# A gated cross-attention block: written-out instruction lists for the first nine steps and the last twelve

## The chip, the cores and the metric

The kernel runs on one core of one Trainium2 chip. The metric is the device time of one execution in microseconds (us), here the median of three runs. The profile is of one further execution with its own time.

## The reference

The input is x of 32 sequences by 64 tokens by 128 features, and a context of the same shape. In float32 the reference computes

```
n  = layernorm(x)
x1 = x + tanh(g_xattn) * cross_attention(n, ctx, mask)     # 16 heads of 8 features
h  = layernorm(layernorm(x1))                              # the second with gain and bias
q, k, v = h @ Wq, h @ Wk, h @ Wv                           # 16 heads of 64 features
q, k = l2norm(q) * q_scale, l2norm(k) * k_scale
a  = softmax(causal(10 * q @ k^T)) @ v @ Wo
h2 = layernorm(a)                                          # with gain and bias
gate = softmax(h2 @ gate_w + gate_b)                       # 8 experts
moe  = sum over e of gate_e * (gelu(h2 @ w1_e + b1_e) @ w2_e + b2_e)
out = x1 + tanh(g_ffn) * layernorm(moe)                    # with gain and bias
```

All eight experts (128 to 512 to 128 features) are computed for every token.

## The kernel before, in words

The tokens are cut into 16 tiles of 128 rows, two sequences each. Four tiles make a group of 512 tokens for the expert mixture.

Each of the five engines has its own list of instructions, executed in order; waits on semaphores join the lists. A semaphore named for a product (x_masked, b_scored, ...) counts the tiles for which it is made.

**Attention.** A software pipeline runs over steps t = 0 to 29. In each engine a function `body(t)` (POOL L405, ScalarE L551, DVE L756, PE L1049) holds each operation once, with a lag: `has(t, 5)` means that the operation works on tile t - 5 in step t. The order inside `body` is written by hand and is the same in all steps. The stages of a tile are, in short:

- x stage: normalize the row tile (x_normed), turn it (x_turned), project it (x_projected), mask queries and keys per head (xq_m, xk_m on POOL), score (x_scored), add the mask (x_masked, DVE), maximum (x_maxed, DVE), subtract (x_shifted, POOL), exponential (x_exped, ScalarE), sum and reciprocal (DVE), scale (x_probs, POOL L445), turn the probabilities through PSUM (ps_t), weight the values, project out (x_out), add to x (x1_made).
- a stage: normalize x1 (a_n, POOL), turn, scale, split in a high and a low part (a_high, a_low on POOL), project q, k and v (`project`, six matmuls of 512 columns each, L984 to L986), squares of q and k on ScalarE, their sums on DVE (L781, L846), the norms applied by DVE (L797, L852), turning of q and k, the scale on POOL (L436).
- b stage: b_scored (PE, L1155), the causal mask and maximum (DVE L786, L789), b_shifted (POOL L460), b_exped (ScalarE L655), b_summed (DVE), b_probs (POOL L430), turned, weighted, copied (b_attended), out-projection (PE L1120), normalized, turned, scaled; then the gate logits and the split h_hi, h_lo.

Three PSUM pairs of banks are shared: ps_s (scores and weighted sums), ps_t (turned matrices and v), ps_q (q and k). The buffers x_sh and b_sh hold one tile each.

**Weights.** fp32r products of a split value are three matmuls (high by high, low by high, high by low). ScalarE copies the high parts (`high`, L530); POOL subtracts the low part of Wq, Wk and Wv (L390), DVE that of w1 and w2 in eight quarters (`low`, L723), two in each of the steps 18 to 21. SP loads the tiles three ahead (`reload`) and the weights between them.

**Mixture.** For each group 32 chunks of 128 hidden features: `hidden(g, k)` (three matmuls), gelu on ScalarE (L548), the high part by DVE (L732, even chunks) or ScalarE (L539, odd), the low part by DVE (`rest`, L740), `second(g, k)` (three matmuls into ps_q). After four chunks DVE weighs the expert's result by the gate (`weigh`, L753) and adds it (`accumulate`). The ring of hidden buffers has four places. Chunks 0 to 7 of group 0 stand at fixed places inside `body` of the steps 21 to 29 (`if t == 21: hidden(0, 0)` and so on); chunks 8 to 31 and the groups 1 to 3 are in `experts`, where `second` comes three chunks behind `hidden`. `keep_bias(g)` on POOL (L403) adds a bias to x1 of one group, in the steps 18, 19, 20 and behind the last step.

## Time and profile before

| | |
|---|---|
| median of three runs | 512.11 us (511.43 to 514.59) |
| the profiled execution | 511.68 us, its span 509.9 us |
| busy: PE, DVE, ScalarE, POOL | 454.0, 411.0, 367.3, 272.8 us |
| mean granted TensorE clock | 0.98 |
| moved by DMA | 20.38 MB |

The span reaches from the first to the last instruction; the rest of the execution's time lies around it. Matmuls are pipelined and their ends are modelled, so consecutive ones overlap in the rows. In a row, "idle before" names what released the engine from its wait.

### The profile page before, as it was taken

The page shows a single profiled execution, that of the slowest core. Times are in us where ns is not written, and L with a number is a line of the kernel's source. Part 1 is how long each engine was busy: PE and PEld are TensorE (multiplying, and loading weights), DVE is VectorE, ACT ScalarE, POOL GpSimd, SP SyncE. Part 2 cuts the span into 40 slices and gives each one's busy share as a digit, 9 for nine tenths or more (in the row PEclk, how much of TensorE's full clock was granted, in tenths as well). Part 3 has the DMA queues.
Part 4 walks back from the last instruction along what each step waited for, and adds up shares of the span by engine and source line. Part 5 has one row for each costly group of instructions (what it writes and reads, how often), then busy time and mean ns, then how long its engine had stood idle before and what let it go on. Part 6 is the DMA issues. An engine that isn't in the chain of part 4 may idle for free.

```text
span 509.9 us, 12541 instructions
## 1 busy us (share of the span) xinstructions
PE 454.0 (89%) x4807; PEld 371.6 (73%) x4807; DVE 411.0 (81%) x711; ACT 367.3 (72%) x658; POOL 272.8 (53%) x273
## 2 busy tenths in 40 slices
PE   3467879999999999999988776899999999999995
PEld 2245657788887888888876665688888888888884
DVE  0727888888899888888888766688889988988996
ACT  2626798888888888788876564666767776776764
POOL 4587798789989999899988654440000000000000
PEclk9868999999999999999999998999999999999999
DMA  4593000000000000000000000050200500230030
GB/s 94 188 304 73 5 17 18 17 3 17 17 19 12 8 17 18 3 3 3 1 3 3 2 3 1 4 164 1 104 3 0 187 0 0 58 127 0 0 82 21
DMA packets 24616, 20.38 MB, mean 40 GB/s; under 512 B 6923, under 2 KB 19014, under 8 KB 24566
## 3 DMA queue, kind: packets, MB, share of 16 engines
q1 hardware_dynamic: 24150, 19.48, 13.0%
q8 instruction: 35, 0.57, 0.5%
q0 software_dynamic: 128, 0.20, 0.3%
q14 instruction: 15, 0.12, 0.1%
q10 hardware_dynamic: 288, 0.00, 0.0%
HBM read 18.56 MB, written 1.11 MB: 39 GB/s over the span
## 4 chain that ended last, share of the span: by engine, by line
PE 53%; POOL 15%; ACT 13%; DVE 13%; issue 3%; SPq 2%; DMA 0%; DVEq 0%; POOLq 0%; ACTq 0%
PE ps_q L984 7%; PE ps_q L986 7%; PE ps_q L985 7%; POOL b_sh L460 5%; PE ps_t L1034 5%; PE ps_y L1120 5%; DVE b_mx L789 4%; DVE b_sh L786 3%; DVE a_ss L781 3%; PE ps_t L984 3%; PE ps_t L986 3%; PE ps_s L984 3%; PE ps_t L985 3%; PE ps_s L986 3%; PE ps_s L985 3%
## 5 line engine op out<-in xcount | busy, mean ns | idle before, releaser
L740 DVE TENSOR_TENSOR hid_lo<-hid,hid_hi 128x512 fp32r<-128x512 f32 x128 | 87.9, 691 | 17.1 <-ACT hid_hi L539 14.8
L512 POOL TENSOR_TENSOR y_v<-y_mv,eps 128x4 f32<-128x4 f32 x3 | 0.6, 201 | 128.0 <-DVE y_mv L908 128.0
L548 ACT ACTIVATE hid<-ps_s,cols 128x512 f32<-128x512 f32 x62 | 42.7, 689 | 23.2 <-PE ps_s L986 23.0
L548 ACT ACTIVATE hid<-ps_t,cols 128x512 f32<-128x512 f32 x62 | 42.6, 688 | 20.2 <-PE ps_t L986 20.2
L984 PE MATMUL ps_q<-hid_hi,w_hi 128*128 128x512 f32 x128 | 50.7, 396 | 0.1
L986 PE MATMUL ps_q<-hid_hi,w_lo 128*128 128x512 f32 x128 | 50.7, 396 | 0.0
L985 PE MATMUL ps_q<-hid_lo,w_hi 128*128 128x512 f32 x128 | 50.5, 395 | 0.0
L460 POOL TENSOR_TENSOR b_sh<-b_sh,b_mx 128x1024 f32<-128x1024 f32 x16 | 30.5, 1906 | 26.3 <-DVE b_mx L789 26.3
L539 ACT CAST hid_hi<-hid 128x512 fp32r<-128x512 f32 x64 | 39.8, 622 | 6.0 <-ACT hid L548 0.7
L1120 PE MATMUL ps_y<-wo_s,b_aT 128*128 128x128 f32 x256 | 33.3, 285 | 6.8 <-ACT b_aT L686 6.1
L1120 PEld LDWEIGHTS ps_y<-wo_s,b_aT 128*128 128x128 f32 x256 | 31.2, 199 | 8.7 <-issue 7.5
L1034 PE MATMUL ps_t<-cst,a_qk 128*128 128x128 f32 x256 | 33.6, 274 | 3.4 <-DVE a_qk L852 3.3
L430 POOL TENSOR_TENSOR b_sh<-b_sh,b_rs 128x1024 f32<-128x1024 f32 x16 | 30.5, 1903 | 4.9 <-DVE b_rs L849 4.9
L1034 PEld LDWEIGHTS ps_t<-cst,a_qk 128*128 128x128 f32 x256 | 28.3, 141 | 5.3 <-ACT a_qT L571 3.9
L409 POOL TENSOR_TENSOR x_sh<-x_sh,x_mx 128x1024 f32<-128x1024 f32 x16 | 30.5, 1906 | 2.8 <-DVE x_mx L828 2.8
L732 DVE CAST hid_hi<-hid 128x512 fp32r<-128x512 f32 x64 | 28.0, 437 | 3.5 <-ACT hid L548 3.0
L984 PE MATMUL ps_q<-wqkv_hi,a_hi 128*128 128x512 f32 x64 | 28.6, 447 | 2.4 <-DVE a_qk L797 1.9
L436 POOL TENSOR_TENSOR a_qT<-a_qT,qk_scale 128x1024 f32<-128x1024 f32 x16 | 30.4, 1899 | 0.7 <-ACT a_qT L571 0.7
L445 POOL TENSOR_TENSOR x_sh<-x_sh,x_rs 128x1024 f32<-128x1024 f32 x16 | 30.5, 1904 | 0.2 <-DVE x_rs L879 0.2
L852 DVE TENSOR_TENSOR a_qk<-ps_q,a_r 128x1024 f32<-128x1024 f32 x16 | 19.6, 1225 | 13.5 <-ACT a_r L566 13.5
L781 DVE TENSOR_REDUCE a_ss<-a_sq 128x16 f32<-128x1024 f32 x16 | 19.5, 1220 | 11.5 <-ACT a_sq L598 11.5
L655 ACT ACTIVATE b_sh<-b_sh 128x1024 f32<-128x1024 f32 x16 | 16.9, 1059 | 16.3 <-POOL b_sh L460 16.3
(217 smaller groups left out, 1408.3 us busy)
## 6 DMA issues: line engine op xcount, KB each, us to landing
gate_rows<-gates_dram SPq DMA_DIRECT2D x32, 256.0 KB, 5.0
w_whole<-in_L_ffn_w_dram SPq DMA_DIRECT2D x8, 512.0 KB, 6.8
x_in<-in_x_dram SPq DMA_DIRECT2D x16, 64.0 KB, 2.0
c_in<-in_ctx_dram SPq DMA_DIRECT2D x16, 64.0 KB, 2.0
m_in<-in_mask_BxSxS_if_dram SPq DMA_DIRECT2D x32, 32.0 KB, 2.1
out_dram<-y_all SPq DMA_DIRECT2D x3, 256.0 KB, 2.5
wqkv_whole<-in_L_ffn_Wq_dram SPq DMA_DIRECT2D x1, 512.0 KB, 3.9
wqkv_whole<-in_L_ffn_Wk_dram SPq DMA_DIRECT2D x1, 512.0 KB, 4.5
```

What stands on the lines that cost most here:

```text
L409: pool.tensor_tensor(x_sh[:, :, :], x_sh[:, :, :], x_mx[:, :].unsqueeze(2).to_broadcast([P, 2 * C, S]), ALU.subtract).then_inc(s["x_shifte ...
L430: pool.tensor_tensor(b_pn[:, :, :], b_p[:, :, :], b_rs[:, :].unsqueeze(2).to_broadcast([P, 2 * C, S]), ALU.mult).then_inc(s["b_probs"], 1)
L460: pool.tensor_tensor(b_sh[:, :, :], b_sh[:, :, :], b_mx[:, :].unsqueeze(2).to_broadcast([P, 2 * C, S]), ALU.subtract).then_inc(s["b_shifte ...
L539: act.copy(hid_hi[:, k % RING, :], hid[:, k % RING, :]).then_inc(hi_act, 1)
L548: act.activation(hid[:, k % RING, :], hid_bank(g, k), ACT.Gelu_apprx_tanh, bias=cols[:, ROW_B1 + k:ROW_B1 + k + 1]).then_inc(hid_done, 1)
L740: dve.tensor_tensor(hid_lo[:, k % RING, :], hid[:, k % RING, :], hid_hi[:, k % RING, :].bitcast(F32), ALU.subtract).then_inc(lo_done, 1)
L781: dve.tensor_reduce(a_ss[:, 0, :], a_sq[:, :, :], AX_X, ALU.add).then_inc(s["q_sumsq"], 1)
L984: pe.matmul(o, l_hi, r_hi, start=start, stop=False)
L985: pe.matmul(o, l_hi, r_lo, start=False, stop=False)
L986: return pe.matmul(o, l_lo, r_hi, start=False, stop=stop)
L1034: last = pe.transpose(ps_t[:, c // 4, (c % 4) * P:(c % 4 + 1) * P], of(c), ident)
L1120: last = pe.matmul(ps_y[:, 0:D], b_aT[:, c, :, :].rearrange("p b q -> p (b q)"), wo_s[:, c, :], start=(c == 0), stop=(c == C - 1))
```

## The change

The operations of each engine's `body` become functions (`do_x_turned(i)`, ...) that take the tile. The steps 0 to 8 and the steps 18 to 29 are no longer calls of `body` but lists written out one call at a time, each engine with its own order; `body(t)` with the old order is called for t = 9 to 17 alone. At the end of step 8 and of step 17 each engine has made the same set of operations as before. Further:

- Tile 1's cross-attention scores go to b_sh instead of x_sh, tile 0's k to ps_t instead of ps_q.
- Waits are added where an order is no longer given by the loop (`early`, and the conditions on i).
- The first loads: the identity alone, then tile 0 of the context, then the three small weights, then the rest of the constants.
- Chunks 0 to 15 of the first group are in the lists, and `experts` starts at chunk 16. The quarters of w1 and w2 are subtracted by DVE at other places: three of each in the list, the last ones behind chunks 17 and 21.
- POOL runs keep_bias 0 to 3 behind all other work; the reciprocal deviation of tile 14 is made there like that of tile 15 (`deviate`).

The core of the diff:

```diff
+        def x_buffer(tile):
+            return b_sh if tile == 1 else x_sh
+        def k_bank(tile):
+            return ps_t if tile == 0 else ps_q
...
-            sp.dma_start(cst[:, :], consts).then_inc(cst_in, 16)
+            sp.dma_start(ident, consts[:, C_ID:C_ID + P]).then_inc(cst_in, 16)
+            sp.dma_start(c_in[:, 0, :], c_t[0:P]).then_inc(cst_in, 16)
...
+            sp.dma_start(cst[:, P:C_END], consts[:, P:C_END]).then_inc(bqk_in, 16)
...
+            def do_b_maxed(i):                       # DVE
+                if i == 0:
+                    done(dve, "x_probs_turned", 2)
+                if i > 10:
+                    done(dve, "b_probs_turned", i)
...
# POOL, the front of the list
+            do_x_normed(0)
+            do_mask_bias(0)
...
+            keep_x(0)
+            do_x_shifted(0)
+            do_xq_masked(1)
+            do_xk_masked(1)
+            do_x_normed(2)
+            keep_x(1)
+            do_x_probs(0)
+            do_mask_bias(2)
+            do_x_shifted(1)
+            low(wqkv_lo, wqkv, wqkv_hi, slice(0, 1), wqkv_high, 1, wqkv_low)
+            do_a_normed(0)
+            do_x_normed(3)
+            do_a_low(0)
+            do_x_probs(1)
...
# ScalarE, the front
+            do_xn_copied(2)
+            high(w1_hi, w1_whole, quarter(0), w1_in[0], w1_high)
+            do_x_probs_copied(0)
+            do_x_attended(0)
...
# PE, the drain
+            for t in range(9, 18):
                 body(t)
+            do_g_projected(10)
+            do_x_out(14)
+            do_k_projected(13)
+            do_b_weighted(11)
+            do_v_projected(12)
...
+            do_x_probs_turned(15)
+            do_x_weighted(15)
+            do_k_projected(14)
+            do_x_out(15)
+            do_v_projected(13)
+            do_g_projected(11)
+            do_b_weighted(12)
+            do_q_turned(14)
...
+            do_b_scored(15)
+            do_b_probs_turned(14)
+            do_g_turned(7)
+            do_b_turned(13)
+            do_b_weighted(14)
+            do_g_projected(13)
+            do_v_projected(15)
+            hidden(0, 0)
+            hidden(0, 1)
+            do_b_out(14)
+            do_b_probs_turned(15)
+            hidden(0, 2)
+            do_b_turned(14)
+            do_b_weighted(15)
+            do_g_projected(14)
+            hidden(0, 3)
+            do_b_out(15)
+            hidden(0, 4)
+            hidden(0, 5)
+            hidden(0, 6)
+            do_b_turned(15)
+            hidden(0, 7)
+            do_g_projected(15)
+            second(0, 0, True)
+            do_g_turned(11)
+            second(0, 1, True)
+            hidden(0, 8)
+            second(0, 2, True)
+            second(0, 3, True)
+            hidden(0, 9)
+            second(0, 4, True)
...
+            ge(pe, out_done, 1)
+            second(0, 8, True)
...
# DVE, the drain
+            do_k_sumsq(14)
+            do_g_biased(11)
+            low(w2_lo, w2_whole, w2_hi, quarter(0), w2_high, 1, w2_low)
+            do_k_normed(14)
+            do_g_maxed(11)
+            do_b_summed(13)
...
+            do_b_maxed(14)
+            do_q_normed(15)
+            low(w1_lo, w1_whole, w1_hi, quarter(0), w1_high, 1, w1_low)
...
+            do_b_maxed(15)
+            do_g_sum_inv(11)
+            do_g_biased(13)
+            low(w2_lo, w2_whole, w2_hi, quarter(1), w2_high, 2, w2_low)
+            do_b_summed(15)
+            do_b_sum_inv(15)
+            low(w1_lo, w1_whole, w1_hi, quarter(1), w1_high, 2, w1_low)
+            do_b_stats(14)
...
+            round_dve(0, 0, True)
+            rest(0, 0)
+            do_g_biased(14)
+            low(w1_lo, w1_whole, w1_hi, quarter(2), w1_high, 3, w1_low)
...
+            weigh(0, 0, True)
+            low(w2_lo, w2_whole, w2_hi, quarter(2), w2_high, 3, w2_low)
...
-                for k in range(8 if first else 0, NK):
+                for k in range(16 if first else 0, NK):
...
+                    if first and k == 17:
+                        low(w1_lo, w1_whole, w1_hi, quarter(3), w1_high, 4, w1_low)
+                    if first and k == 21:
+                        low(w2_lo, w2_whole, w2_hi, quarter(3), w2_high, 4, w2_low)
# POOL, the end
+            do_h_high(15)
+            do_g_done(15)
+            keep_bias(0)
+            keep_bias(1)
+            keep_bias(2)
+            do_h_low(15)
             keep_bias(3)
```

## Rows read from the trace of the kernel before

**Rows 1.** The page, busy time, share of the span and instructions of each engine.

```profile
PE 454.0 (89%) x4807; PEld 371.6 (73%) x4807; DVE 411.0 (81%) x711; ACT 367.3 (72%) x658; POOL 272.8 (53%) x273
```

**Rows 2.** Busy time by stage: stretch, length, engines with instructions, PEclk, DMA share, GB/s.

```profile
0.00:20.00 20.00, 9.01 (x35) 6.25 (x35) 5.73 (x20) 9.00 (x20) 8.51 (x17) 1.00 0.58 155
20.00:56.00 36.00, 20.66 (x156) 15.00 (x156) 20.04 (x33) 20.28 (x41) 29.71 (x29) 0.76 0.53 148
56.00:108.00 52.00, 46.22 (x716) 37.90 (x720) 43.76 (x67) 44.06 (x82) 44.26 (x41) 1.00 0.05 14
108.00:257.00 149.00, 145.40 (x2284) 123.18 (x2275) 131.25 (x211) 124.41 (x247) 135.81 (x139) 1.00 0.04 10
257.00:304.70 47.70, 39.43 (x652) 32.45 (x649) 37.38 (x51) 32.14 (x55) 34.18 (x30) 1.00 0.01 2
304.70:332.45 27.75, 21.27 (x223) 17.21 (x224) 17.68 (x30) 14.94 (x26) 12.29 (x13) 0.94 0.04 9
332.45:498.00 165.55, 165.55 (x726) 134.82 (x725) 147.75 (x286) 117.21 (x179) 8.01 (x9) 1.00 0.17 55
```

**Rows 3.** The same by 2 us (PE, PEld, DVE, ACT, POOL; PEclk near the end).

```profile
22.00:24.00 2.00, 0.00 (x0) 0.00 (x0) 1.45 (x3) 1.85 (x3) 1.76 (x3) 0.50 0.10 28
```

**Rows 4.** Timeline of POOL, 20 to 61 us: start, duration, operation, idle before.

```profile
25.95 1.90 POOL L445 TENSOR_TENSOR x_sh<-x_sh,x_rs 128x1024 f32<-128x1024 f32 x1
...
41.42 1.90 POOL L445 TENSOR_TENSOR x_sh<-x_sh,x_rs 128x1024 f32<-128x1024 f32 x1
...
60.63 1.91 POOL L460 TENSOR_TENSOR b_sh<-b_sh,b_mx 128x1024 f32<-128x1024 f32 x1 [2.23 <-DVE b_mx L789]
```

**Rows 5.** The loads of w1 and w2, issue and time to landing.

```profile
L334 SPq DMA_DIRECT2D w_whole<-in_L_ffn_w_dram x4: 469/470/597, 24.9 to 26.5; - x4
...
DMA to landing us min/median/max: 4.3/6.8/8.8
```

**Rows 6.** Timeline of PE, 257 to 333 us.

```profile
292.98 0.50 PE L984 MATMUL ps_q<-wqkv_hi,a_hi 128*128 128x512 f32 x1 [1.94 <-DVE a_qk L797]
...
302.49 1.09 PE L1034 MATMUL ps_t<-cst,b_sh 128*128 128x128 f32 x8 [0.54 <-ACT a_kT L595]
303.51 1.16 PE L1155 MATMUL ps_s<-a_kT,a_qT 64*64 64x64 f32 x64
...
312.25 3.46 PE L1120 MATMUL ps_y<-wo_s,b_aT 128*128 128x128 f32 x16 [3.47 <-ACT b_aT L686]
...
322.01 2.05 PE L1120 MATMUL ps_y<-wo_s,b_aT 128*128 128x128 f32 x16 [0.72 <-DVE b_gl L820]
```

**Rows 7.** Timeline of DVE, 272 to 300 us.

```profile
278.43 1.75 DVE L723 TENSOR_TENSOR w_lo<-w_whole,w_hi 128x1024 fp32r<-128x1024 f32 x1
...
281.23 1.20 DVE L846 TENSOR_REDUCE a_ss<-a_sq 128x16 f32<-128x1024 f32 x1
...
297.12 1.20 DVE L846 TENSOR_REDUCE a_ss<-a_sq 128x16 f32<-128x1024 f32 x1
```

**Rows 8.** Groups of DVE, 257 to 333 us: count, busy us, mean ns, idle before.

```profile
L723 DVE TENSOR_TENSOR w_lo<-w_whole,w_hi 128x1024 fp32r<-128x1024 f32 x8 | 13.5, 1684 | 0.0
```

**Rows 9.** Groups of the mixture, 332.45 to 498 us.

```profile
L740 DVE TENSOR_TENSOR hid_lo<-hid,hid_hi 128x512 fp32r<-128x512 f32 x119 | 81.7, 690 | 15.6 <-ACT hid_hi L539 13.3
```

**Rows 10.** Timelines of DVE and POOL, 340 to 350 us.

```profile
342.94 1.52 DVE L732 CAST hid_hi<-hid 128x512 fp32r<-128x512 f32 x1
...
342.43 1.74 POOL L403 TENSOR_TENSOR x_all<-x_all,tg_b 128x512 f32<-128x512 f32 x1
```

**Rows 11.** Timeline of DVE, b_mx (L789) of tiles 1, 2, 4 and 12.

```profile
75.68 1.22 DVE L789 TENSOR_REDUCE b_mx<-b_sh 128x16 f32<-128x1024 f32 x1
...
93.07 1.22 DVE L789 TENSOR_REDUCE b_mx<-b_sh 128x16 f32<-128x1024 f32 x1
...
126.25 1.22 DVE L789 TENSOR_REDUCE b_mx<-b_sh 128x16 f32<-128x1024 f32 x1
...
257.19 1.22 DVE L789 TENSOR_REDUCE b_mx<-b_sh 128x16 f32<-128x1024 f32 x1
```

More of the change, by code:

```diff
@@ L250, in done, with early @@
                 eng.wait_ge(s[product], min(value, TILES))
+        def early(eng, product, value, tile):
+            if tile < 4:
+                done(eng, product, value)
+        def x_buffer(tile):
+            return b_sh if tile == 1 else x_sh
+        def k_bank(tile):
+            return ps_t if tile == 0 else ps_q
         def group_done(eng, product, value):
@@ L257, in landed @@
         def landed(eng, sems, tile, each=1):
-            eng.wait_ge(sems[tile % INB], 16 * each * (tile // INB + 1))
+            first = 1 if sems is cm_ins and tile % INB == 0 else 0
+            eng.wait_ge(sems[tile % INB], 16 * (each * (tile // INB + 1) - first))
         def places(t):
@@ L599, in body @@
[L599 to L600 removed]
+                    do_q_squared(t - 5)
                 if has(t, 7):
[L602 to L606 removed]
@@ L693, in _ @@
+            gelu(0, 10)
+            gelu(0, 11)
+            round_act(0, 9)
+            gelu(0, 12)
+            round_act(0, 11)
+            gelu(0, 13)
+            round_act(0, 13)
+            gelu(0, 14)
+            gelu(0, 15)
+            round_act(0, 15)
+            for k in range(16, NK):
                 gelu(0, k)
@@ L881, in _ @@
-            for t in range(TILES + LAGS - 1):
-                body(t)
-            round_dve(0, 4, True)
-            rest(0, 4)
-            rest(0, 5)
-            round_dve(0, 6, True)
-            rest(0, 6)
-            rest(0, 7)
-            weigh(0, 0, True)
             def accumulate(g, e, first):
@@ new lines, in _ @@
+            for t in range(9, 18):
+                body(t)
+            do_q_sumsq(14)
+            do_q_normed(14)
+            do_b_maxed(13)
+            do_x1_made(15)
+            do_a_moments(15)
+            do_k_sumsq(14)
[4 more added lines that the diff above has]
+            do_b_summed(13)
+            do_b_stats(12)
+            do_b_moments(12)
+            do_b_sum_inv(13)
@@ new lines, in do_q_turned, with do_b_out @@
+            def do_q_turned(i):
+                if i == 0:
+                    done(pe, "k_normed", 1)
+                done(pe, "v_copied", i)
+                transposes(lambda c: a_qk[:, 0, 2 * c:2 * c + 2, :].rearrange("p h d -> p (h d)")).then_inc(s["q_turned"], 1)
+            def do_b_out(i):
+                if i == 0:
+                    pe.wait_ge(small_in, 32)
+                done(pe, "g_biased", i)
+                done(pe, "b_attended", i + 1)
+                if 10 < i < 13:
+                    done(pe, "a_scaled", i + 4)
+                for c in range(C):
+                    last = pe.matmul(ps_y[:, 0:D], b_aT[:, c, :, :].rearrange("p b q -> p (b q)"), wo_s[:, c, :],
+                                     start=(c == 0), stop=(c == C - 1))
+                last.then_inc(s["b_out"], 1)
@@ new lines, in do_x_weighted @@
+            def do_x_weighted(i):
+                done(pe, "x_probs_copied", i + 1)
+                for b in range(2):
+                    for j in range(4):
+                        for h in range(2):
+                            last = pe.matmul(ps_x[32 * j:32 * (j + 1), b * S:(b + 1) * S],
+                                             xv_m[:, i % 2, b, h, 32 * j:32 * (j + 1)], x_pT[:, b, j, h, :],
+                                             start=(h == 0), stop=(h == 1))
+                last.then_inc(s["x_weighted"], 1)
@@ L1211, in _ @@
+            second(0, 10, True)
+            second(0, 11, True)
+            hidden(0, 15)
+            second(0, 12, True)
             LAG = 3
@@ L1219, in experts @@
             def experts(g, first):
-                for k in range(8 if first else 0, NK):
+                for k in range(16 if first else 0, NK):
                     hidden(g, k)
```

1514 lines of the change are left out of this document (1048 added, 466 removed).

## The prediction, made before the change was timed

> **What bounds the kernel now.** I read the table of busy time first. PE is busy 89% of the span [rows 1], and a busy PE says little until the stages are cut apart, so next comes the table of busy time by stage [rows 2]. The reader is to see three kinds of stage. In the nine middle steps (108 to 257 us) PE is busy 145.4 of 149 us, and in the mixture after 332.45 us it is busy all of 165.55 us: both are PE's, and the change leaves their code alone but for what it moves into the mixture. The rest is where PE waits: 11.0 us idle before 20 us, 15.3 us in 20 to 56, 5.8 us in 56 to 108, 8.3 us in 257 to 304.7 and 6.5 us in 304.7 to 332.45. Since PE's work is the same in both kernels, a gain is PE idle time, or slow PE time, that goes away; nothing else can move the end. Slow time is in the windows of 2 us: the granted clock is 0.50, 1.2 GHz, at 22 to 24 us, where PE issues nothing [rows 3], and its mean over 20 to 56 us is 0.76 [rows 2]. Once more it costs in the drain: the out-projection of tile 14 takes 3.46 us behind an idle of 3.47 us, that of tile 15 takes 2.05 us [rows 6], so 1.4 us.
>
> **The fill (tiles 0 to 8's first stages).** The steps' work up to the end of step 8 is the same set on every engine; only its order, a second score buffer (b_sh for tile 1), a second bank for tile 0's keys and the order of the first loads change. What orders the front is POOL: busy 29.7 of 36 us in 20 to 56 [rows 2], every large operation 1.90 us [rows 4]. I walked POOL's new list with the durations of the trace. The first attention's score product needs no longer wait behind the value mask and starts about 1.6 us earlier; tile 0's probabilities on POOL start near 23.5 us and not at 25.95 [rows 4], as they no longer stand behind a weight subtraction. Tile 1's, which had to wait for tile 0's buffer and started at 41.42, start near 36. But then POOL has all three weight subtractions, five row normalizations and four masks ahead of tile 0's second-attention work, and ScalarE has copies of w1 and w2 ahead of tile 0's key squares. By that walk the first b_shifted, at 60.63 us before [rows 4], comes near 59: I take a gain of 1 us at this point, with 6 us (all that POOL idles in 20 to 56, 36 less 29.7) as the upper bound and a loss of 2 as the lower. The lower bound has a mechanism: ScalarE's list now holds the copy of w1's first quarter in front of tile 0's probabilities (ready near 27.5). Landing took 4.3 to 8.8 us from the issue, which was at 24.9 us at the soonest [rows 5]; the issue itself hangs on the first x_biased, now some 5 us earlier. So by 25 to 29 us it has landed: cost 0 to 2 us, and behind it would stand everything of ScalarE. SP's queue gets one more load (the constants in two pieces) and the first context tile earlier, before the three first weights; w1 and w2 are issued earlier and still stand ahead of tile 5's inputs, which DVE wants only after tile 2's sums, near 40 us. I cost those moves at nothing; the cover is POOL's work.
>
> From 56 to 108 us PE works 46.2 of 52 us. That stretch loses at most its 5.8 us of idle time. POOL's idle in it is 7.7 us (52 less 44.3), so POOL allows it too. POOL waits 2.23 us for b_mx before its first b_shifted [rows 4], a wait of order, not of work. A written order that has the other tile's work ready can close most of it: I take 3.5 of 5.8. **Fill: 1 + 3.5 = 4.5 us**, bounds -2 and 12.
>
> **The nine middle steps.** Same bodies; three waits are added for tiles above 10 only, on events that stand earlier in PE's own list or were met long before. Cost 0, covered by order; PE idles 3.6 us in 149 [rows 2], so no gain either.
>
> **The drain up to tile 15's scores.** The b_scored of tile 15 starts at 303.51 and ends at 304.7 [rows 6]. Between 257 and there PE idles 8.3 of 47.7 us; the largest wait is 1.94 us for q_normed [rows 6]. What the new lists do: (a) PE projects k for tile 14 ahead of v (saves 1.6 us of place), and DVE sums k's squares of tile 14 at once, not behind a weight subtraction and b_sum (278.43 to 281.23) [rows 7]; one subtraction stays before k_normed. Together some 2 us. (b) The turned probabilities of the tile before no longer stand ahead of b_scored for tiles 14 and 15: 1.0 us each [rows 6]. (c) Two of the four subtractions that stood before tile 15's scores go behind them; the sum of squares at 297.12 can start at about 296.7, when ScalarE has squared: 0.4 us [rows 7]. (d) 0.3 us of smaller waits. Sum 2 + 2 + 0.4 + 0.3 = 4.7 us, so b_scored(15) ends at 304.7 - 4.7 = 300.0, of which 1.3 us is work put later (1.0 us of turned probabilities and 0.3 us of turned gates, which PE still has to do). Bounds: 0, and 9.6 (8.3 idle plus that 1.3).
>
> **The drain's tail.** From 304.7 to 332.45, where PE begins its ninth chunk, is 27.75 us, of which 6.5 idle and 1.4 slow: 19.9 us of work. After the change it is 21.2 us of work with the 1.3 us put later. PE gets v of tile 15, two chunks and the out-projection of tile 14 while tile 15's softmax runs. My walk, with T the end of b_scored(15): b_attended(14) T+4.5, out-projection of 14 T+6.4 at full clock, probabilities of tile 15 ready T+9.1, its weighting T+11.3, its out-projection T+13.5 (17.3 us behind T before: 322.01 less 304.7) [rows 6], first product of the second matrices T+19.5, nine chunks and four products done T+22.5. So 27.75 - 22.5 = 5.3 us; it leaves 1.3 us of idle time. Bounds 0 and 6.6. Behind it gate rows must be there for weigh(0, 0), some 5 us behind the turned gates, as before; PE's new wait for it stands before its ninth product and I cost it at nothing: DVE is there first.
>
> **What is given back in the mixture.** DVE is the second limit there: 147.75 of 165.55 us busy [rows 2]; before its hid_lo it idles 15.6 us over 119 chunks [rows 9], 0.13 us a chunk. The change puts on it, from chunk 16 on, two weight subtractions that were in the drain. The eight took 1.68 us each, 13.5 in all [rows 8], the shortest seen 1.2. And POOL's keep_bias 0 to 2 move from steps 18 to 20 to beside these chunks. The one that stood there before took 1.74 us on POOL and stretched a 0.42 us cast of DVE to 1.52 [rows 10]: 1.1 us for DVE each. DVE gets 2 x 1.2 + 3 x 1.1 = 5.7 us late, catches up 0.13 a chunk, and PE has about 2 us of reserve: a chunk's product comes three chunks, 4.2 us, after its first product (165.55 / 119 = 1.39 us a chunk), and the subtraction takes 0.69 of it [rows 9], gelu and cast ahead of it about as much each. So 0 to 3.7 us; I take the middle, 2.
>
> The Trainium skill ("SBUF — State Buffer", SBUF: two separate sides) speaks against this part: the port pair shared by the two engines is an exclusive lock, and the loser waits for the whole instruction, which the stretched pair of [rows 10] bears out. By the rule each keep_bias costs up to its own 1.28 us, and the two subtractions collide as well; then the given-back time would be its upper bound 3.7 and the run 501.3.
>
> **Sum.** 4.5 + 4.7 - 1.3 + (27.75 - 22.5 + 1.3) - 2 = 4.5 + 4.7 + 5.3 - 2 = 12.5 us. The profiled execution took 511.68 (span 509.9 and 1.8 around it): 499.2. The median of the three runs is 512.11, 0.4 above it: **499.6 us**. A difference under about 1% (5.1 us) can't be told from no change by a measurement of this kernel; its runs spread 511.43 to 514.59.
>
> **Rivals.** *Both ends pack tight* (0.18): the written order closes nearly all idle time behind 20 us. For it: POOL and PE both have room in both ends, and a fuller PE from 20 us on would also shorten the half-clock stretch. Against: tile 0 and tile 15 are chains, nothing hides them. Fill 8, drain 14, less 1: 512.1 - 21 = 491.
>
> *The ends gain little* (0.21): DVE and POOL get in each other's way in tile 15's tail and over chunks 8 to 24, and the front of the fill is late. The lows of 1.68 against 1.2 us [rows 8] and the stretched cast speak for it. Fill 1, drain 8, given back 3.7: 5.3, so 506.8; up to 509 with a fill at its lower bound.
>
> *Slower* (0.06): the middle steps settle in a worse step time. They go at 16.4 us a step (b_mx of tile 4 at 126.25, of tile 12 at 257.19: 130.9 / 8) [rows 11]; the loop inherits another offset between the engines from the list, and nine steps follow. In the fill one step took 17.4 us (75.68 to 93.07) [rows 11], so such offsets exist. It needs (12.5 + 5.1) / 9 = 2.0 us a step to end slower by 1%; at 2.3 us it gives 499.6 + 20.7 = 520. Against it: PE is 98% busy there, and a bound engine brings lists back to its pace.
>
> **Chances and range.** The forecast, 494 to 504, has 0.55. Faster by over 1%: 0.55 + 0.18 + half of 0.21 = 0.83; within 1%: the other half and a third of 0.06, 0.13; slower 0.04. The range goes from 489 (the tight rival with 2 us more) to 507.5 (the small gain): left out are about 0.05 below and 0.12 above.
>
> **What would show it.** The step time of b_mx in the middle stays 16.4 us; b_mx of tile 4, at 126.25 before [rows 11], starts near 121.7; b_scored(15) ends 9 us earlier than 304.7; no out-projection over 2.1 us in the drain; DVE reaches chunk 24 late, with PE gaps of at most 2 us in all. It is wrong if PE waits for a weight copy of ScalarE before 40 us, if the middle steps' pace changes, or if PE's gaps past chunk 16 sum to over 4 us.

## The result: 0.9% slower, where 2.4% faster was forecast

After the change the kernel takes 516.57 us, the median of 13 runs (515.61 to 520.53), against 512.11 (511.43 to 515.04) for before on the same chip: a ratio of 1.0093, 95% interval 1.0072 to 1.0114 (ratios here are formed from all executions, so they differ a little from the ratio of the medians). The forecast was 499.6 us with a range of 489 to 507.5. The sign was wrong.

The profiled execution of after took 520.53 us (span 518.7), 4 us over its median: the executions of one kernel fall into groups of time, most with a mean granted clock of their own (after: 515.6 to 516.0 us at 0.990, 516.6 at 0.97, 518.2 to 518.5 at 0.983, 520.0 to 520.5 at 0.958 to 0.974). This trace is one of the highest group, so its differences are taken apart first and weighed against the median later.

The page of after, busy time by engine, beside [rows 1]:

```profile
PE 465.2 (90%) x4807; PEld 380.2 (73%) x4807; DVE 410.9 (79%) x711; ACT 368.9 (71%) x656; POOL 272.8 (53%) x275
```

PE has the same number of instructions and 11 us more of busy time: slow PE time. The table by stage, cut near the places of [rows 2]; 0 to 20 and 82 to 117 us, both at a clock of 1.00, are left out (stretch, length, PE, PEld, DVE, ACT, POOL, granted clock, DMA share, GB/s):

```profile
20.00:56.00 36.00, 25.32 (x156) 18.76 (x156) 17.77 (x30) 23.85 (x46) 29.95 (x29) 0.91 0.51 147
56.00:82.00 26.00, 19.16 (x236) 15.08 (x237) 17.12 (x25) 16.13 (x32) 16.81 (x16) 0.80 0.06 16
117.00:264.00 147.00, 143.86 (x2248) 121.66 (x2244) 129.42 (x210) 122.83 (x243) 134.28 (x137) 1.00 0.04 10
264.00:311.50 47.50, 39.04 (x648) 32.47 (x647) 34.72 (x50) 31.58 (x54) 26.63 (x26) 1.00 0.01 2
311.50:340.00 28.50, 24.87 (x240) 20.27 (x241) 19.03 (x34) 18.26 (x28) 10.53 (x13) 0.94 0.13 35
340.00:506.00 166.00, 162.96 (x706) 131.83 (x705) 149.76 (x282) 114.06 (x174) 17.00 (x14) 0.99 0.16 50
```

The half-clock stretch that before has in 20 to 56 us is mostly gone there (0.91 against 0.76) and is found at 56 to 82 instead (0.80), and the mixture is no longer all PE (3.0 us idle in 166). To place a difference I use one event per tile, DVE's b_mx. Tiles 0, 1, 12, 13, 14 and 15 of after (timeline of DVE), to be held against [rows 11]:

```profile
59.50 1.22 DVE L1222 TENSOR_REDUCE b_mx<-b_sh 128x16 f32<-128x1024 f32 x1
81.88 1.22 DVE L1222 TENSOR_REDUCE b_mx<-b_sh 128x16 f32<-128x1024 f32 x1
...
264.03 1.22 DVE L1222 TENSOR_REDUCE b_mx<-b_sh 128x16 f32<-128x1024 f32 x1
282.94 1.22 DVE L1222 TENSOR_REDUCE b_mx<-b_sh 128x16 f32<-128x1024 f32 x1
297.44 1.22 DVE L1222 TENSOR_REDUCE b_mx<-b_sh 128x16 f32<-128x1024 f32 x1
312.52 1.22 DVE L1222 TENSOR_REDUCE b_mx<-b_sh 128x16 f32<-128x1024 f32 x1
```

Tile 0 is level with before (59.33); tile 1 is 6.2 us late (75.68 before), tile 12 is 6.84 late (257.19 before). The middle steps take 16.36 us in both kernels. So the traces' difference of 8.8 us (518.7 less 509.9) falls into three parts: **+6.84 in the fill**, all of it but 0.6 between tiles 0 and 1; **-3.2 in the drain**, for nine chunks and four products are done at 336.1, where 332.45 + 6.84 = 339.3 was due (before has eight chunks and five products done at 332.45, the same amount of work); **+5.15 behind that** (518.7 less 336.1 is 182.6; before 509.9 less 332.45 is 177.45).

What PE does on the way to the b_mx of tiles 0 and 1 (timeline of PE in after; in brackets the idle time ahead and what ended it):

```profile
49.70 0.47 PE L1779 MATMUL ps_y<-cst,a_n 128*128 128x128 f32 x1 [3.08 <-POOL a_n L524]
50.02 1.97 PE L1714 MATMUL ps_t<-cst,a_qk 128*128 128x128 f32 x8
...
62.31 2.08 PE L1886 MATMUL ps_s<-xk_m,xq_m 64*128 64x256 f32 x8
...
72.30 0.45 PE L1862 MATMUL ps_x<-cst,x_n 128*128 128x128 f32 x1 [2.56 <-issue]
73.47 1.94 PE L1714 MATMUL ps_t<-cst,a_qk 128*128 128x128 f32 x8 [0.51 <-DVE a_qk L1293]
```

Eight transposes take 1.04 to 1.09 us at full clock and 1.94 to 1.97 here: PE idles for 2.6 to 3.1 us and then works at half clock. The first of these stretches (48 to 56 us) stands ahead of b_scored(0), on the chain of tile 0; the others (62 to 66 and 72 to 80 us) on that of tile 1. And POOL, at the place where the forecast's walk ended (its timeline; beside [rows 4]):

```profile
62.24 0.80 POOL L518 TENSOR_SCALAR x_n<-x_in,x_mv,x_ln 128x128 f32<-128x128 f32 x1 [3.89 <-ACT x_ln L818]
...
63.42 1.90 POOL L487 TENSOR_TENSOR b_sh<-b_sh,b_mx 128x1024 f32<-128x1024 f32 x1
```

b_shifted(0) begins at 63.42, not near 59: b_mx is ready at 60.7, but x_normed(5) and keep_x(4) stand ahead of it, and x_normed(5) waits for x_rstd(5), which stands behind two w2 copies, three more copies and q_rnorm(1) in ScalarE's list.

In the mixture, DVE in after:

```profile
350.30 1.78 DVE L1185 TENSOR_TENSOR y_T<-y_T,e_out 128x512 f32<-128x512 f32 x1
352.01 1.77 DVE L1160 TENSOR_TENSOR hid_lo<-hid,hid_hi 128x512 fp32r<-128x512 f32 x1
353.70 2.30 DVE L1143 TENSOR_TENSOR w_lo<-w_whole,w_hi 128x1024 fp32r<-128x1024 f32 x1
```

POOL's three keep_bias and the PE behind them:

```profile
349.71 5.21 POOL L418 TENSOR_TENSOR x_all<-x_all,tg_b 128x512 f32<-128x512 f32 x3
...
358.33 0.50 PE L1664 MATMUL ps_q<-hid_hi,w_hi 128*128 128x512 f32 x1 [2.84 <-DVE hid_lo L1160]
```

The three DVE operations take 0.68, 0.69 and 1.21 us alone. They lose 3.3 us, PE waits 2.84 for a hid_lo behind them, and its clock is then 0.74 at 358 to 360 us and 0.50 at 360 to 362.

### The profile page after: what moved, and what is told of

The parts are those of the page before. It is cut to its first block, busy times and chain, and to the rows that moved or that the text cites. A ratio compares the mean times of both kernels' runs of the same rounds, so it can differ in the third digit from the quotient of the medians.

```text
span 518.7 us, 12583 instructions
## 1 busy us (share of the span) xinstructions
PE 465.2 (90%) x4807; PEld 380.2 (73%) x4807; DVE 410.9 (79%) x711; ACT 368.9 (71%) x656; POOL 272.8 (53%) x275
## 4 chain that ended last, share of the span: by engine, by line
PE 62%; POOL 13%; DVE 10%; ACT 9%; issue 3%; SPq 2%; DMA 0%; DVEq 0%; POOLq 0%; ACTq 0%
PE ps_t L1714 8%; PE ps_q L1664 8%; PE ps_q L1666 7%; PE ps_q L1665 7%; PE ps_y L1809 4%; PE ps_t L1664 4%; PE ps_t L1665 3%; PE ps_t L1666 3%; POOL b_sh L487 3%; PE ps_s L1664 3%; PE ps_s L1666 3%; PE ps_s L1665 2%; DVE b_mx L1222 2%; DVE b_sh L1219 2%; POOL a_n L524 2%
## 5 line engine op out<-in xcount | busy, mean ns | idle before, releaser
L1160 DVE TENSOR_TENSOR hid_lo<-hid,hid_hi 128x512 fp32r<-128x512 f32 x128 | 89.6, 706 | 14.4 <-ACT hid_hi L718 12.1
L1714 PE MATMUL ps_t<-cst,a_qk 128*128 128x128 f32 x256 | 35.8, 286 | 3.2 <-ACT a_v L840 2.5
L1209 DVE TENSOR_REDUCE a_ss<-a_sq 128x16 f32<-128x1024 f32 x16 | 19.5, 1220 | 20.8 <-ACT a_sq L777 20.8
L1714 PEld LDWEIGHTS ps_t<-cst,a_qk 128*128 128x128 f32 x256 | 30.1, 148 | 5.6 <-ACT a_v L840 1.7
L1809 PE MATMUL ps_y<-wo_s,b_aT 128*128 128x128 f32 x256 | 31.6, 277 | 2.0 <-ACT b_aT L866 1.2
L1809 PEld LDWEIGHTS ps_y<-wo_s,b_aT 128*128 128x128 f32 x256 | 29.9, 191 | 2.8 <-issue 2.7
L1664 PEld LDWEIGHTS ps_q<-hid_hi,w_hi 128*128 128x128 f32 x128 | 24.2, 189 | 9.6 <-DVE hid_lo L1160 4.6
L431 POOL TENSOR_TENSOR x_sh<-x_sh,x_mx 128x1024 f32<-128x1024 f32 x15 | 28.6, 1903 | 1.8 <-DVE x_mx L1273 1.7
L466 POOL TENSOR_TENSOR x_sh<-x_sh,x_rs 128x1024 f32<-128x1024 f32 x15 | 28.5, 1901 | 1.0 <-DVE x_rs L1327 0.8
L1666 PEld LDWEIGHTS ps_q<-hid_hi,w_lo 128*128 128x128 f32 x128 | 24.2, 189 | 5.7
## 6 DMA issues: line engine op xcount, KB each, us to landing
w_whole<-in_L_ffn_w_dram SPq DMA_DIRECT2D x8, 512.0 KB, 6.2
wqkv_whole<-in_L_ffn_Wq_dram SPq DMA_DIRECT2D x1, 512.0 KB, 4.0
wqkv_whole<-in_L_ffn_Wk_dram SPq DMA_DIRECT2D x1, 512.0 KB, 4.7
```

What stands on the lines that cost most here:

```text
L431: pool.tensor_tensor(x_buffer(i)[:, :, :], x_buffer(i)[:, :, :], x_mx[:, :].unsqueeze(2).to_broadcast([P, 2 * C, S]), ALU.subtract).then_i ...
L1160: dve.tensor_tensor(hid_lo[:, k % RING, :], hid[:, k % RING, :], hid_hi[:, k % RING, :].bitcast(F32), ALU.subtract).then_inc(lo_done, 1)
L1664: pe.matmul(o, l_hi, r_hi, start=start, stop=False)
L1666: return pe.matmul(o, l_lo, r_hi, start=False, stop=stop)
L1714: last = pe.transpose(ps_t[:, c // 4, (c % 4) * P:(c % 4 + 1) * P], of(c), ident)
L1809: last = pe.matmul(ps_y[:, 0:D], b_aT[:, c, :, :].rearrange("p b q -> p (b q)"), wo_s[:, c, :], start=(c == 0), stop=(c == C - 1))
```

## The experiments

Each run was timed beside before on one chip, and its ratio is against that; the chips differ from run to run, and before's median on them is 512.0 to 512.8 us. "From tile 12" is the span less the start of b_mx of tile 12: 252.7 us for before, 254.7 for after. It sets the fill's part off from the rest.

**1 and 2: undo one half each.** First, steps 0 to 17 and the loads of before, with the new lists behind them:

```
-            do_x_normed(0) ... (the written fill) ... for t in range(9, 18): body(t)
+            for t in range(18): body(t)          # body, loads of before
             do_x_shifted(14) ... (drain's lists of after)
```

> The fill undone: the loop over steps 0 to 17 and the loads are those of before, the drain's and the mixture's lists those of after. Theory A (the written fill is what loses, 6.8 us in the traces, the drain's lists bring 3.2 us by chunk 9, and collisions in chunks 16 to 22 take 5.2 back): 512.1 - 3.2 + 5.2 = 514.1 us, 512.5 to 515.5, with the ninth chunk and fourth product done about 3 us earlier than before, counted from b_mx of tile 12. Rival B (the drain's lists gain the 10 us of the prediction when the fill doesn't disturb them): 502 to 506 us. Rival C (the fill costs nothing; the later mixture does all of it): 516 to 517 us.

Second, the other way round:

```
-            for t in range(9, 18): body(t) ... (drain's lists, sixteen chunks)
+            for t in range(9, TILES + LAGS - 1): body(t)   # body of before, eight chunks
```

> The drain undone: loads and first nine tiles as in after, from step 9 on the loop, its special steps and the mixture's start as in before. Theory A: only the fill's loss is left, 6.8 us if every execution has the slow TensorE stretches that the profiled one had (518.9 us), less where it hasn't: 514.5 to 519 us. Rival C (fill worth nothing): 512 us. The prediction's step on the fill (4.5 us gained) would give 507.6 us.

Measured: 515.68 us (ratio 1.0047, 1.0027 to 1.0067) for the first and 516.42 us (1.0076, 1.0047 to 1.0106) for the second. Either half alone makes the kernel slower. The first one's profiled execution (513.73 us) shows theory A's figures: tile 12 at 257.33, level with before, and 254.6 us from tile 12, so the new drain with its mixture loses 1.9 us net. Its median lies 0.2 us over the range stated for A and under that for C, and rival B, the forecast's own 10 us for the drain, is out by 10 us. In the second tile 12 comes at 260.48, 3.3 us late. The medians don't add (3.5 and 4.2, both together 4.5 us); executions of one kernel differ by as much, and nothing further was tried on it. They differ in the fill too: the same written fill brings tile 12 3.3 us late here, 5.7 in the third run's trace and 6.8 in after's.

**3: the collisions in the mixture.** The four keep_bias go where POOL idles:

```
+            keep_bias(0)
             do_b_shifted(13)
...
             do_b_probs(13)
+            keep_bias(1)
...
+            keep_bias(2)
+            keep_bias(3)
             do_b_shifted(15)
```

> After, with the four keep_bias (1.74 us each) out of chunks 16 to 21 of the mixture and in GpSimd's idle places of the drain: ahead of b_shifted(13), behind b_probs(13), two ahead of b_shifted(15). Theory A (GpSimd and VectorE slow each other there: hid_lo 1.77 instead of 0.69, y_T 1.78 instead of 0.68, then TensorE waits 2.84 us and falls to half clock): 516.6 - 5 = 511.6 us, 510.5 to 513.5. Rival D (the VectorE queue would be late there anyway, from the two weight copies at chunks 17 and 21): at most 1.5 us less, 515 to 516.6 us.

Measured 513.15 us (0.9998, 0.9971 to 1.0026), against 516.57 for after. DVE beside the same chunks in this kernel:

```profile
347.49 0.69 DVE L1160 TENSOR_TENSOR hid_lo<-hid,hid_hi 128x512 fp32r<-128x512 f32 x1
348.10 0.95 DVE L1185 TENSOR_TENSOR y_T<-y_T,e_out 128x512 f32<-128x512 f32 x1
...
349.57 1.21 DVE L1143 TENSOR_TENSOR w_lo<-w_whole,w_hi 128x1024 fp32r<-128x1024 f32 x1
```

The two copies of chunks 17 and 21 are still there, at 1.21 and 1.22 us, and PE has no wait over 0.25 us between 323 and 378 us. From tile 12 it takes 248.6 us: 6.1 less than after, of which after's slow stretches at 320 and 358 us are a part. The medians differ by 3.4 us, where rival D allowed 1.5. So the mixture's loss is keep_bias beside DVE, not the copies: rival D falls.

**4: hold PE's clock in the fill.** Dummy transposes, no part of the result, fill PE's waits:

```
+            keep_turning(20)      # transposes of ident into ps_y[:, 2 * P:3 * P]
             do_a_turned(1)
```

> After, with dummy transposes of the identity into a free bank in five idle places of TensorE in the fill (20 ahead of a_turned(1), 7 ahead of b_scored(0), 8 ahead of x_weighted(2), 13 ahead of x_turned(5), 6 ahead of the turned x_probs(3)); they fill waits and are no part of the result. Theory A2 (of the fill's loss about 4 us is TensorE at half clock in 48 to 56, 62 to 66 and 72 to 80 us): b_mx of tile 1 begins at about 77.5 instead of 81.88 us, the median is 512.5 to 514 us if all executions had those stretches, nearer 515.5 if only the upper group of times (518 to 520) has them, and that group is gone. Rival E (in-order waits of POOL and ScalarE set the fill, and the clock only stretches what would wait): b_mx of tile 1 stays within 1 us and the median at 516 to 517 us.

Measured 516.14 us (1.0067, 1.0041 to 1.0094). The table by stage in this kernel:

```profile
20.00:56.00 36.00, 26.50 (x249) 20.16 (x249) 19.26 (x32) 25.85 (x48) 31.49 (x31) 1.00 0.52 148
56.00:82.00 26.00, 21.71 (x255) 17.46 (x256) 19.18 (x28) 17.17 (x36) 18.58 (x18) 1.00 0.06 16
```

The b_mx of tiles 0, 1 and 12 in it:

```profile
57.34 1.22 DVE L1222 TENSOR_REDUCE b_mx<-b_sh 128x16 f32<-128x1024 f32 x1
76.73 1.22 DVE L1222 TENSOR_REDUCE b_mx<-b_sh 128x16 f32<-128x1024 f32 x1
...
258.88 1.22 DVE L1222 TENSOR_REDUCE b_mx<-b_sh 128x16 f32<-128x1024 f32 x1
```

The clock is full from 20 to 82 us. Against the profiled after that is 5.2 us at tile 12 and in the span (513.5): 2.2 us at tile 0's b_mx already, 3.0 more by tile 1's. The upper groups are gone: six runs at 515.3 to 516.7, all at 0.991. But they are where after's lowest group already was. So the clock explains the profiled execution, and of the median 0.4 us (with the dummies' own cost, if they have one, still in it). That it explains the whole spread is not shown: the eighth run has the same dummies, and twelve executions of it go from 510.1 to 514.4 us, the four slowest at clocks of 0.995 to 0.998. What stays with a full clock is 19.39 us from tile 0 to tile 1, where before needs 16.35.

**5 to 7 and 10: what the drain's list can give.** Fifth, the fill of before with the third's drain:

> Both repairs together: the loop and loads of before for steps 0 to 17, then the drain's and mixture's lists with the four keep_bias in GpSimd's idle places. Theory A (fill and collisions are separate losses and the drain's list is worth about 3 to 4 us): b_mx of tile 12 at 257.3 us (first experiment) and 248.6 us from there to the end (third experiment) give a span of 505.9 and a time of 507.7 us; 507 to 511. Rival (the executions differ in TensorE's slow stretches, and the mean of these is what moved in the third experiment): 512 to 513 us, no faster than before.

Measured 510.83 us (0.9947, 0.9925 to 0.9969), its lowest group 508.7, from tile 12 248.6. The two repairs add, as the theory said. In this run's trace the fill of before itself is late: b_mx(0) comes at 62.76 us, 3.1 to 3.7 later than in the other traces with this fill, and the granted clock is 0.50 from 40 to 52 us, where before's is back at 1.00 by 44. So the old fill can lose to a slow stretch too. Sixth, a second buffer for tile 14:

```
+        def b_buffer(tile): return x_sh if tile == 14 else b_sh
-                    done(dve, "b_probs_turned", i)                # i > 10
+                    done(dve, "b_probs_turned", i if i < 14 else 14 * (i - 14))
```

> The kernel of the fifth experiment, with the logits of tile 14 in x_sh (free since the turned x_probs of tile 15) instead of b_sh, so that b_causal of tiles 14 and 15 need not wait for the turned b_probs of the tile before. Theory (the prediction's step on the turned probabilities gained nothing because b_sh is one buffer): b_mx of tile 14 is 1.2 us and b_mx of tile 15 1.0 to 2 us earlier, the stall of TensorE ahead of the turned b_probs of tile 15 falls from 2.5 to about 1.5 us, the time by 1 us against the fifth. Rival (TensorE's own order sets that place): within 0.3 us of it.

Measured 507.84 us (0.9909, 0.9877 to 0.9942); from tile 12 247.6, 0.9 less than the fifth. The gain is nearly all tile 15's (0.9 us; tile 14 gained 0.3 where 1.2 was expected), and PE's stall fell from 2.47 to 1.59 us. In after the wait reads, on DVE:

```profile
311.26 1.22 DVE L1219 TENSOR_TENSOR b_sh<-ps_s,cst 128x1024 f32<-128x1024 f32 x1 [1.40 <-PE ps_t L1714]
...
314.33 2.47 DVE L1143 TENSOR_TENSOR w_lo<-w_whole,w_hi 128x1024 fp32r<-128x1024 f32 x1
```

It waits for the very transposes (tile 14's turned probabilities, which read b_sh) that the list had put behind b_scored(15). Seventh, a copy and three chunks moved:

```
             do_b_sum_inv(15)
-            low(w1_lo, w1_whole, w1_hi, quarter(1), w1_high, 2, w1_low)
...
             do_b_normed(14)
...
             rest(0, 0)
+            low(w1_lo, w1_whole, w1_hi, quarter(1), w1_high, 2, w1_low)      # DVE
...
+            hidden(0, 0)
             do_b_scored(15)
+            hidden(0, 1)
             do_b_turned(13)
+            hidden(0, 2)
             do_b_probs_turned(15)                                            # PE
```

> The sixth experiment's kernel, with VectorE's low half of w1 quarter 1 moved behind b_normed(14) (it stretched GpSimd's b_probs(15) to 2.75 from 1.90 us), and hidden chunks 0, 1 and 2 moved into TensorE's idle places ahead of b_scored(15), b_turned(13) and the turned b_probs(15), chunk 2 in the free half of ps_q. Theory: turned b_probs(15) starts 0.85 us earlier and 0.7 us less work lies behind it: 1.5 us less than the sixth, 2.6 less than the fifth. Rival (TensorE is the bound from chunk 0 on and the stall only moves): 0 to 0.5 us.

Measured 510.16 us (0.9935, 0.9912 to 0.9958) and 248.2 us from tile 12, not the 1.5 us less than the sixth that were expected but 0.5 more in the trace: a miss. PE in this kernel:

```profile
313.31 1.06 PE L1651 MATMUL ps_t<-cst,b_sh 128*128 128x128 f32 x8 [1.42 <-POOL b_sh L448]
315.68 1.79 PE L1706 MATMUL ps_s<-b_pT,a_v 64*64 64x64 f32 x64 [0.82 <-ACT b_pT L779]
```

Turned b_probs(15) comes 0.86 us earlier, counted from tile 12, as expected; but the chunks that covered PE's waits are gone, and the clock is 0.50 at 316 to 318 us. So the tenth leaves the chunks alone:

> The sixth experiment's kernel with the low half of w1 quarter 1 behind b_normed(14) and no hidden chunk moved. Theory (VectorE's copy stretches GpSimd's b_probs(15), 0.85 us on the chain that TensorE waits for): b_probs(15) 1.90 instead of 2.75 us, turned b_probs(15) 0.85 us earlier counted from b_mx of tile 12, time 0.8 us under the sixth's 506.7 (its fastest group) or 507.8 (its median): 505.9 to 507. Rival (what the chunks moved in the seventh didn't spoil, something behind does): equal to the sixth within 0.3 us.

Measured **505.82 us (0.9874, 0.9846 to 0.9902)**, the best kernel here, 246.8 us from tile 12, 0.8 less than the sixth. The intervals of the fifth, sixth, seventh and tenth overlap from one to the next, so their order rests on the traces as much as on the medians. POOL in the tenth:

```profile
306.06 1.90 POOL L489 TENSOR_TENSOR b_sh<-b_sh,b_mx 128x1024 f32<-128x1024 f32 x1 [2.10 <-DVE b_mx L1202]
...
310.72 1.90 POOL L446 TENSOR_TENSOR b_sh<-b_sh,b_rs 128x1024 f32<-128x1024 f32 x1 [1.34 <-DVE b_rs L1268]
```

b_probs(15) takes 1.90 us, in after 2.75:

```profile
318.44 2.75 POOL L444 TENSOR_TENSOR b_sh<-b_sh,b_rs 128x1024 f32<-128x1024 f32 x1 [1.30 <-DVE b_rs L1288]
```

**8, 9, 11 to 14: can the written fill be put right by its order?** The eighth:

```
             high(w2_hi, ..., quarter(1), ...)
+            do_q_rnorm(1)
+            do_x_rstd(5)
             high(w2_hi, ..., quarter(2), ...)          # ScalarE
+            do_q_normed(1)
             do_x1_made(2)                              # DVE
+            do_k_projected(1)
             do_v_projected(0)                          # PE
```

> The fourth experiment's kernel (dummy transposes hold TensorE's clock in the fill) with keep_bias as in the third, and four places of the written fill changed: ScalarE's q_rnorm(1) and x_rstd(5) between the two w2 copies instead of behind them and three copies more, VectorE's q_normed(1) ahead of x1_made(2), TensorE's k_projected(1) ahead of v_projected(0). Theory (what the fill loses with the clock held is the order of tile 1's chain in the lists): from b_mx(0) to b_mx(1) 17 us instead of the 19.39 of the fourth experiment (before: 16.35), and about 2 us less than the 510.3 to 511 us that the third reached with a clock of 0.992, so 508.5 to 509.5. Rival (the front simply lacks the work of five tiles in flight and its steps can't be shorter): 19 us or more between the two, 510.3 to 511 us.

It also has the third run's places for keep_bias. Measured 512.12 us (0.9976, 0.9955 to 0.9998), tile 0 to 1 20.6 us: a miss. x_normed(5) did come at 57.25 us, but keep_x(4) is next in POOL's list and waits 3.93 us for x1_made, so b_shifted(0) still begins at 62.40. Each of these waits hides another.

The ninth has, beside these:

```
+            do_b_shifted(0)
             do_x_normed(5)
             keep_x(4)
-            do_b_shifted(0)                            # POOL; and as told below
```

> The eighth experiment left b_shifted(0) behind keep_x(4), which waits for x1_made of tile 3's predecessor, and k_squared(1) behind v_copied(0), so it gained nothing (20.6 us from b_mx(0) to b_mx(1)). Here the written fill has tile 0's and tile 1's chain ahead in every list: GpSimd's b_shifted(0) ahead of x_normed(5) and keep_x(4); ScalarE's b_exped(0) ahead of a_rstd(2), k_squared(1) ahead of v_copied(0), k_rnorm(1) ahead of xq_copied(4); VectorE's b_summed(0) ahead of x_masked(3), k_normed(1) ahead of xv_masked(4); with the dummy transposes (all but those ahead of x_turned(5)), and the drain with early keep_bias, x_sh for tile 14 and VectorE's low half of w1 quarter 1 behind b_normed(14). Theory (order in the lists): 17.6 us between the two b_mx (8th: 20.6, 4th: 19.4, before: 16.35), b_mx of tile 12 near 258 us, time near 507 us. Rival (the front's steps can't be shorter, whatever the order): 19 us or more, time 509 us or more.

Measured 508.56 us (0.9922, 0.9896 to 0.9948): b_shifted(0) at 59.56, yet 19.5 us from tile 0 to 1 and tile 12 at 259.94. The time is good for its drain (246.8 from tile 12); the fill is no better than the fourth's. Without the dummies:

> The ninth experiment's kernel without any dummy transposes. If TensorE's slow stretches in the fill cost what the fourth experiment showed (5 us in an execution that has them all): b_mx of tile 1 up to 4 us later than in the ninth and the time 507 to 511 us in groups; if the better order leaves too few idle places for the clock to fall, within 1 us of the ninth.

Measured 509.72 us (0.9955, 0.9935 to 0.9975), tile 12 0.9 us later: with this order the dummies are worth about 1 us.

The twelfth and the thirteenth put tile 1's keys first:

```
             do_x_turned(4)
+            do_k_projected(1)
             done(pe, "xn_copied", 5)                   # PE
+            do_q_normed(1)
             do_b_maxed(0)                              # DVE
+            do_b_probs(0)
             do_x_shifted(3)                            # POOL
```

> In the ninth experiment b_scored(0) and b_scored(1) are still 17.9 us apart, because k_projected(1) begins 7.7 us after b_scored(0), behind six other entries of TensorE's list, and b_causal(1) waits for the turned b_probs(0). Here q_normed(1) is ahead of b_maxed(0) and k_projected(1) in TensorE's wait of 1.7 us for xn_copied(4); k_squared(1), k_sumsq(1), k_rnorm(1) and k_normed(1) follow as early, GpSimd's b_probs(0) is ahead of x_shifted(3), and x_turned(5) behind q_projected(2). Theory (list order): k_projected(1) near 58.5 us, b_mx(0) 1.2 us later than in the ninth and 17 us or less from there to b_mx(1) (9th: 19.5), b_mx of tile 12 at 257 to 258.5 us, time 505.5 to 507.5 us. Rival (the front can't be shorter): b_mx of tile 12 at 259.5 us or later, time 508.5 us or more. It has dummy transposes in two idle places only, ahead of a_turned(1) and of b_scored(0).

> The twelfth experiment's kernel without any dummy transposes: what the same order is worth where TensorE's clock may fall. If the clock costs what it did between the ninth and the eleventh (0.9 us at b_mx of tile 12): 1 us more than the twelfth; if an idle place of 3 us ahead of a_turned(1) brings the slow stretches of the profiled execution of after: 2 to 5 us more.

Measured 510.03 us (0.9960, 0.9939 to 0.9980) and 511.39 us (0.9978, 0.9961 to 0.9994). Without dummies tile 12 comes at 263.96 in the trace, 2.9 us later. The twelfth missed its numbers (19.8 us, tile 12 at 261.08). On PE:

```profile
67.45 1.09 PE L1720 MATMUL ps_t<-cst,a_qk 128*128 128x128 f32 x8 [0.99 <-ACT a_qT L754]
72.08 0.71 PE L1670 MATMUL ps_q<-wqkv_hi,a_hi 128*128 128x512 f32 x1 [3.53 <-POOL a_lo L443]
```

k_turned(1) is 3.3 us earlier than in the fourth, and then PE stands 3.53 us for a_low(2) and goes on at half clock. The fourteenth clears that too:

```
+            do_a_low(2)
+            do_q_scaled(1)
             do_x_shifted(3)                            # POOL
+            do_k_copied(1)
+            do_q_squared(2)
             do_x_exped(3)                              # ScalarE
+            do_q_sumsq(2)
+            do_b_maxed(1)
             do_x_summed(3)                             # DVE
```

> In the twelfth experiment k_turned(1) began 3.3 us earlier than in the fourth, but TensorE then waited 3.53 us for a_low(2), which stands in GpSimd's list behind b_probs(0), x_shifted(3) and xq_masked(4). Here the rest of tile 1's chain goes ahead of tile 3's softmax in every list: GpSimd's a_low(2) and q_scaled(1) ahead of x_shifted(3), ScalarE's k_copied(1) and q_squared(2) ahead of x_exped(3), VectorE's q_sumsq(2) and b_maxed(1) ahead of x_summed(3). Theory (list order is all that the front lacks against the loop): b_mx(0) to b_mx(1) 15.5 to 16.5 us (12th 19.8, before 16.35); if what is put back (x_probs(3)) doesn't cost it again at tile 2, b_mx of tile 12 at 257 us and the time 506 to 507.5 us. Rival (what is moved ahead of one chain delays the other by as much): b_mx(1) early, but b_mx(1) to b_mx(2) longer than the 17.4 us of all runs so far by what was gained, b_mx of tile 12 at 259 to 261 us, 508.5 to 510.5 us.

Measured 514.26 us (1.0007, 0.9985 to 1.0028). Tile 0 to 1 takes 15.38 us, as the theory said (15.5 to 16.5), less than before's 16.35. And tile 1 to 2 takes 26.5 us instead of 17.4. On PE:

```profile
79.22 1.08 PE L1720 MATMUL ps_t<-cst,x_sh 128*128 128x128 f32 x4 [6.12 <-POOL x_sh L470]
```

It waits for x_probs(3), which was put back. The rival's kind of outcome (early at tile 1, lost at tile 2) came, by far more than it said: tile 12 at 265.73.

## Why the prediction was wrong, point by point

- **"I cost those moves at nothing; the cover is POOL's work", and "b_shifted comes near 59".** For b_shifted at 59 the b_mx(0) must start near 57.7, 1.3 us ahead as in before. In the profiled execution it started at 59.50, behind a half-clock stretch; at full clock (fourth run) at 57.34, so up to there the walk holds if the clock does. But there it stopped, one instruction short: b_shifted(0) began at 63.42, and at 62.30 in the fourth run, behind x_normed(5) and keep_x(4); the stated loss of 2 ended at 62.6. The failed term is the 1 us, sign and size.
- **"It can close most of it: I take 3.5 of 5.8."** This was the step that failed hardest. It argued from idle time that an order could use, without walking the order that was written. Measured from tile 0 to tile 12: 6.7 us more than before in the profiled execution, 3.7 more with the clock held (fourth run, which is 1.7 late at tile 12 because it was 2.0 early at tile 0). b_mx of tile 4 was to start near 121.7; it started at 132.88 (127.68 in the fourth). The loop's order of before, with the same instructions, gives 126.
- **The clock.** I read PE's slow stretch at 22 us [rows 3] as time that a fuller PE would win back. After has it no more, but three stretches at 48 to 80 us instead, the first of them on the chain of tile 0. That one took back what the early stages had won: b_mx(0) is level with before (59.50 and 59.33), and 2.0 us ahead of it where the clock was held. All three together cost 5.2 us against the fourth run. The forecast held the clock to be a gain only, with no term for slow stretches at new places.
- **The middle steps, 0.** Right: 16.36 us. The slower rival that I wrote down (a new pace there) did not occur; the loss sat where I had put a gain.
- **The drain, 4.7.** Measured 1.3: b_scored(15) ends at 310.2, 46.2 us behind tile 12's b_mx, 47.5 before. Part (b), 2 us for the turned probabilities placed later, is the plain error: b_sh is one buffer, the next tile's causal add waits for its reader, and the list writes that wait out. I read PE's list without asking who writes b_sh next. The sixth run shows what the buffer is worth: 0.9 us. Part (a) came where it was looked for and went no further: counted from b_mx(12), k_normed(14) starts 2.3 us earlier than in before (287.70 us; before 283.12) and b_scored(14) 1.1 us earlier, yet b_mx(14) is level, its causal add waiting for the turned b_probs(13). What (c) gave was not measured. By the offset of 6.84 b_mx(13) is 2.7 us late (q_normed(14) stands ahead of it).
- **The tail, 5.3.** Measured 1.9 (25.9 us from b_scored(15) to nine chunks and four products, before 27.75). The walk gave T+22.5. Missing were DVE's wait for the turned b_probs(14) (1.0), a POOL operation stretched from 1.90 to 2.75 by a copy on DVE (the tenth run: 0.83), and PE's half clock behind the 2.48 us stall, which made the eight transposes 1.90 us. The half clock did leave the out-projections (1.95 and 2.02 us, before 3.46 and 2.05), as the forecast had it.
- **Given back, 2 of 0 to 3.7.** Measured 5.15, outside the bounds. The mechanism was named rightly, the size was not. I took [rows 10]'s 1.1 us for each keep_bias, which the three DVE operations bear out, and then subtracted a reserve of 2 us; what I left out is that PE's wait of 2.84 us ends in a stretch at half clock. Eight matmuls behind it start 0.43 us apart instead of 0.23, an estimated 1.5 us; with the wait that is 4.4 of the 5.15, and the rest was not taken apart. My criterion, gaps over 4 us, did not even trip: the idle time is 3.0 of 166 us. The Trainium skill ("SBUF — State Buffer", SBUF: two separate sides) says that the loser waits for the whole instruction; a copy that DVE does in 1.22 us alone took 2.47 beside a POOL operation that kept its 1.90, which agrees, and the rule's 3.7 us was nearer than my 2. Beside keep_bias it agrees less well: DVE lost 1.1 us each time and POOL, at 1.74 instead of 1.26, lost 0.5 as well.

So no step but the middle had its size right; of the 10 us expected of drain and tail 3.2 came, against 5.15 given back and whatever the fill lost. In the median the loss is 4.5 us; the profiled execution is one of the three slowest, and which stretches the others have was not traced. One sum of the forecast is off: the little-gain rival with the fill at its lower bound is 506.8 + 3 = 509.8, not 509; nothing was worked out from it.

**What stays open.** That the fill's loss lies in the order is shown in one direction: the first run has it gone with before's order, the fourteenth takes 4.5 us off tile 1 and puts 9 on tile 2, part of it at half clock. The first run puts the loads, tile 1's second score buffer and tile 0's bank back as well, so it does not separate these from the order; what speaks against the loads is that behind 56 us no wait of after ends in a DMA. Whether any written order does better than the loop's was not found: four more orders were tried. Why before itself has groups (511.1 to 512.2 us at 0.980, but 513.7 to 513.9 at 0.993) wasn't tried; the fifth run's trace shows one thing that can make such a difference, a longer half-clock stretch in the fill.

## What to carry to other kernels

Idle time in a fill is not time that a new order wins: walk the written list to the next tile's same event, on every queue, and count each wait that stands ahead of a ready instruction. When an instruction is put later in one engine's list, ask who writes its input buffer next; a chain through one buffer gives the time straight back. And where two engines were seen to slow each other, put the one's work where the other waits: here four small operations moved into idle places of the drain were worth 3.4 us in the median on after and 4.9 on the first run's kernel.

## What the runs showed of the hardware that I had not expected

- PE's clock falls behind short waits in the drain and mixture too: 0.85 at 320 to 322 us around a wait of 2.48 us, 0.74 at 358 to 360 around one of 2.84, 0.50 at 316 to 318 in the seventh run behind waits of 1.42 and 0.82 us. The third run passes the same 2.48 us stall at full clock, so the wait alone does not decide it.
- A higher mean clock is no shorter time: before has a group at 0.993 (513.7 to 513.9 us beside the first run) that is about 2 us slower than the one at 0.980 (511.1 to 512.2); the seventh kernel takes 507.1 to 507.7 us at 0.978 and 510.5 to 510.8 at 0.989.
- keep_bias takes 1.26 us in POOL's idle places (third run) and 1.74 beside DVE: in the mixture both sides of the pair are slower.
